# One divided attention unit instead of two, maxima turned by DMA, and a new order

### Which function is being tuned?

```python
x = x + attention(layernorm(x))          # per head: causal softmax(q k^T / sqrt(8)) v, then @ Wo.T + bo
h = layernorm(x)
logits = h @ gate_w.T
sel, rw = argmax(logits), sigmoid(max(logits))
for e in range(8):
    xs = h * (rw * (sel == e))[:, None]
    out = out + (xs @ w_up[e].T * silu(xs @ w_gate[e].T)) @ w_down[e].T
x = x + out
```

### What was edited?

Only unit 7 is divided by query tile; unit 6 is done whole, so its slots run 6, 7.0, 7.1. Its columns and its number of slots (seven) stay; it has one split, one turn and one gather instead of two each. Unit 7's maxima are turned by a DMA transpose and no longer by TensorE and ScalarE. The bias of set 2 (keys and queries of the late half) is added by GpSimd and no longer by VectorE, and the copies of set 0's high parts are made by GpSimd and no longer by ScalarE. VectorE makes other gather and row copies than before. The table of priorities is new.

```diff
-SPLIT = (UNITS - 2, UNITS - 1)
+SPLIT = (UNITS - 1,)
...
-M_BY_PE = {0, 1, 2, 3, 7}
+M_BY_PE = {0, 1, 2, 3}
...
-POOL_SPLITS, POOL_BIAS, ACT_FANS, ACT_HI, ACT_MID, ACT_FAN_HI = {2}, set(), {0, 1, 2}, {1}, set(), {0}
-DVE_COPIES = {('gather', 6, 1), ('gather', 7, 0), ('gather', 7, 1), ('k_rows', 0, 0, 1)}
+POOL_SPLITS, POOL_BIAS, ACT_FANS, ACT_HI, ACT_MID, ACT_FAN_HI = {2}, {2}, {0, 1, 2}, {1}, set(), set()
+DVE_COPIES = {('gather', 1, 0), ('gather', 5, 0), ('gather', 7, 1), ('k_rows', 0, 0, 0), ('q_rows', 0, 0)}
...
-ADJUST = {('mean', 0): 89.46, ('own', 0): 30.29, ('values_in', 0): 99.39, ('values_in', 1): 145.87, ('bias_q', 0): 154.62,
...
+ADJUST = {('mean', 0): 109.27, ('keys', 0): -82.68, ('keys', 1): -65.1, ('q_turn', 0, 0): -100.84, ('rest', 1): 39.33,
...
```

More of the change, by code:

```diff
@@ new lines @@
+ADJUST = {('mean', 0): 109.27, ('keys', 0): -82.68, ('keys', 1): -65.1, ('q_turn', 0, 0): -100.84, ('rest', 1): 39.33,
+    ('rows', 0, 2): 106.04, ('piece', 0, 0, 0): -136.52, ('piece', 0, 2, 0): -83.01, ('max', 0, 2, 0): -7.3,
+    ('split', 0, 0): 94.39, ('split', 1, 0): 127.74, ('piece', 2, 0, 0): -355.39, ('max', 2, 1, 0): 8.01,
+    ('piece', 2, 2, 0): -348.89, ('piece', 4, 0, 0): -548.47, ('piece', 4, 0, 1): -369.5, ('piece', 4, 1, 0): -453.23,
+    ('piece', 4, 1, 1): -424.29, ('piece', 4, 2, 0): -471.74, ('piece', 4, 2, 1): -575.48, ('piece', 4, 3, 0): -428.7,
+    ('piece', 4, 3, 1): -458.44, ('piece', 5, 0, 0): -257.68, ('piece', 5, 0, 1): -222.03, ('piece', 5, 1, 0): -242.68,
+    ('piece', 5, 1, 1): -286.59, ('piece', 5, 2, 0): -191.2, ('piece', 5, 2, 1): -323.56, ('piece', 5, 3, 0): -310.81,
+    ('piece', 5, 3, 1): -321.7, ('piece', 6, 0, 0): -189.12, ('piece', 6, 0, 1): -154.97, ('piece', 6, 1, 1): -232.24,
+    ('piece', 6, 2, 0): -67.3, ('piece', 6, 2, 1): -126.23, ('piece', 6, 3, 0): -119.59, ('piece', 6, 3, 1): -65.88,
+    ('piece', 7, 0, 0): -88.47, ('piece', 7, 1, 0): -76.32, ('piece', 7, 2, 0): 84.46, ('piece', 7, 3, 0): 40.85,
+    ('load', 0): 65.92, ('values', 1): 168.06, ('load', 18): -99.67, ('exp', 21, 0): -153.19, ('load', 22): -100.94,
+    ('exp', 22, 0): 27.9, ('load', 24): 16.85, ('values', 25): 352.56, ('exp', 27, 1): -139.93, ('values', 27): -183.88,
+    ('values', 36): 51.66, ('weigh', 0, 1): -79.56, ('route', 0): -160.61, ('tanh', 0): -111.1, ('expert', 0, 0): 22.62,
+    ('expert', 0, 1): 35.94, ('down', 0): 22.46, ('base', 1): 187.6, ('weigh', 1, 0): 73.62, ('weight', 1): 33.77,
+    ('down', 1): 189.65, ('base', 2): 173.19, ('weigh', 2, 0): 258.16}
```

### What did one profiled run look like?

How to read it: one execution, slowest core, us unless ns; L and a number is a source line. 1 busy time by engine, 2 the same in 40 slices (tenths; PEclk the granted TensorE clock), 3 DMA queues, 4 the chain that set the end, 5 groups by cost and what they waited for, 6 DMA issues and landing times.

```text
span 103.1 us, 4176 instructions; the slowest of 8 cores (102.1 to 103.1 us)
## 1 busy us (share of the span) xinstructions
PE 95.5 (93%) x1807; PEld 64.7 (63%) x1807; DVE 72.0 (70%) x155; ACT 59.4 (58%) x138; POOL 23.6 (23%) x59
## 2 busy tenths in 40 slices
PE   5989999789789999999999999999999999899990
PEld 3769997555345645543355485677688677688790
DVE  5138699999997999999988535695863510465751
ACT  5001077663239788789696997923594978224110
POOL 7506708999211001000100103002000100303000
PEclk9999999999999999999999999999999999999999
DMA  1937200079999500200040100001000100000001
GB/s 13 240 132 198 114 0 3 0 143 105 186 198 194 104 6 6 54 6 0 6 51 0 32 0 6 0 6 25 0 6 9 48 3 6 0 6 0 0 0 51
DMA packets 12098, 5.06 MB, mean 49 GB/s; under 512 B 11184, under 2 KB 11568, under 8 KB 12080
## 3 DMA queue, kind: packets, MB, share of 16 engines
q1 hardware_dynamic: 11936, 4.53, 24.3%
q10 hardware_dynamic: 144, 0.26, 0.8%
HBM read 1.78 MB, written 0.26 MB: 20 GB/s over the span
## 4 chain that ended last, share of the span: by engine, by line
PE 64%; DVE 21%; DMA 5%; POOL 4%; issue 3%; ACT 1%; POOLq 0%; DVEq 0%
PE ps L1326 17%; PE ps L1295 10%; DVE low_top L1050 9%; PE ps L1412 8%; PE ps L1266 8%; DMA front_f<-front 5%; PE ps L1424 4%; DVE top_p L1048 2%; POOL rstd L710 2%; PE ps L1159 2%; PE ps L1353 2%; PE ps L1305 2%; PE ps L1405 2%; DVE tok L1008 1%; PE ps L1390 1%
## 5 line engine op out<-in xcount | busy, mean ns | idle before, releaser
L887 ACT ACTIVATE prob<-ps 128x512 f32<-128x512 f32 (+2 forms) x80 | 39.7, 567 | 7.8 <-PE ps L1295 4.8
L1048 DVE TENSOR_REDUCE top_p<-ps 128x2 f32<-128x1024 f32 (+3 forms) x32 | 31.2, 1020 | 6.9 <-PE ps L1266 4.7
L1326 PE MATMUL ps<-prob,v_all 128*9 128x128 f32 (+3 forms) x480 | 22.8, 295 | 0.2 <-DVE sums L1039 0.2
L1266 PE MATMUL ps<-rows 48*64 48x512 bf16 (+3 forms) x192 | 16.1, 340 | 2.0 <-DVE low_top L1050 1.1
L1295 PE MATMUL ps<-rows_m,rows 50*64 50x128 bf16 (+3 forms) x480 | 16.1, 232 | 0.4
L1159 PE MATMUL ps<-still 128*128 128x256 bf16 x89 | 13.4, 305 | 1.2 <-DVE still L931 1.2
L1295 PEld LDWEIGHTS ps<-rows_m,rows 50*64 50x64 bf16 x480 | 9.4, 106 | 8.0 <-ACT prob L887 3.1
L1326 PEld LDWEIGHTS ps<-prob,v_all 128*9 128x9 f32 x480 | 9.3, 89 | 5.9 <-issue 1.4
L790 POOL CAST tok<-low_top 128x8 bf16<-128x8 f32 (+1 forms) x10 | 2.1, 212 | 43.9 <-DVE low_top L1058 39.1
L1050 DVE TENSOR_REDUCE low_top<-ps 128x2 f32<-128x256 f32 (+3 forms) x16 | 11.9, 817 | 0.0
L1159 PEld LDWEIGHTS ps<-still 128*128 128x128 bf16 x89 | 9.4, 110 | 3.7 <-DVE still L931 1.2
(11 more groups left out here) (125 smaller groups left out, 125.8 us busy)
## 6 DMA issues: line engine op xcount, KB each, us to landing
expert_f<-experts SPq DMA_DIRECT2D x1, 768.0 KB, 5.1
front_f<-front SPq DMA_DIRECT2D x1, 384.0 KB, 5.5
table_f<-table SPq DMA_DIRECT2D x1, 329.0 KB, 6.0
x_sb<-x ACTq DMA_DIRECT2D x1, 256.0 KB, 5.7
out<-y SPq DMA_DIRECT2D x1, 128.0 KB, 1.7
out<-y SPq DMA_DIRECT2D x2, 64.0 KB, 1.6
rows<-tok SPq DMA_TRANSPOSE x6, 4.7
rows_m<-tok SPq DMA_TRANSPOSE x4, 2.7
```

The costliest lines, as they stand in the source:

```text
L887: a_.activation(prob[:, i % NB, r, 0:2 * cols], ps[:, PLACE["load", i][r], 0:2 * cols], ACT.Exp, scale=SCALE).then_inc(done[signal(e)], 1)
L1048: v.tensor_reduce(top_p[:, n, :, j, a], scores, AX.X, ALU.max).then_inc(done[signal(e)], 1)
L1266: last = mm(ps[half:half + Q, to[r], 0:keys], query_rows(held, n)[:, j, half:half + Q], key_rows(held, u, KB * a, keys // P)[:, :, s, :], ...
L1326: last = mm(ps[32 * g:32 * g + VCOLS, BANK_V, q0:q0 + cols], v_all[:, j, u * GH + g, :], prob[:, i % NB, r, at + s * cols:at + (s + 1) * c ...
```

### How fast was the old version?

| what | before |
|---|---|
| median of 3 runs | 105.76 us (105.74 to 106.14) |
| profiled execution, its own time | 105.23 us |
| its span (slowest core) | 103.1 us |
| granted TensorE clock, all slices | 1.00 |
| TensorE busy | 95.5 us (93%) |
| VectorE busy | 72.0 us (70%) |
| ScalarE busy | 59.4 us (58%) |
| GpSimd busy | 23.6 us (23%) |
| 20 to 30 us: TensorE / VectorE / ScalarE busy | 8.43 / 10.00 / 3.71 us |
| 40 to 50 us, likewise | 9.89 / 9.71 / 8.67 us |
| 80 to 90 us, likewise | 9.40 / 2.89 / 7.24 us |
| TensorE busy, 95 to 103 us | 5.68 us of 8 |

### What happened to the run time?

Slower: a run takes 1.3% more time than it did.

| | before | after |
|---|---|---|
| median | 105.95 us (4 runs) | 107.56 us (4 runs, 107.15 to 109.35) |
| ratio | | 1.0127, 95% interval 1.0079 to 1.0176 |
| profiled execution, its own time | 105.23 us | 107.54 us |
| its span (slowest core) | 103.1 us | 105.6 us |
| spans of the eight cores | 102.1 to 103.1 us | 103.9 to 105.6 us |

The account below looks back on a forecast made before the run. VectorE was taken to bound about 12 to 29 us, TensorE 30 to 89 us, then a dependent chain of some 12 us. Terms -0.5, -0.3 and +0.2 us sum to -0.6, giving 105.2 us, range 103.9 to 106.5 us.

Parts of the forecast that it names:

- the first stage: About 12 to 29 us, VectorE the limit: without set 2's biases its maxima start about 0.5 us earlier.
- The three terms of the sum: Priced changes over the whole kernel: -0.5 us from 12 to 29 us, -0.3 to 89 us, +0.2 after the last gather.
- the middle: From 30 to 89 us, TensorE full: about 0.6 us of its work saved, of which fillers may eat half.
- the tail: Chain of some 12 us after the last gather: feed 1, with four slots beside it, adds 0 to 0.5 us.
- GpSimd is idle there: Where set 2's biases stood on the chain, GpSimd idled 3.47 us, so it should take them without delaying set 2.
- The DMA transpose of the last maxima: For unit 7: maxima found at 80.7 us, transpose 2.3 to 3.6 us, load not wanted before about 84 us.
- the way to a loss: Last maxima's transpose late, TensorE waits about 1 us, feed 1 crowds the end by 0.5 us: 106.6 us.

### Why was the prediction wrong?

The prediction was 105.2 us, faster by 0.6 us; it came out 107.56 against 105.95 us. The main cause of the loss is a late and long DMA transpose in the first stage. On VectorE the new order puts a maximum ahead of the last subtraction for which the transposes of the key and query rows wait, and that subtraction takes 0.96 instead of 0.42 us beside GpSimd's work. The transpose of unit 3's rows is issued 0.75 us later and takes 5.7 instead of 3.9 us, its rows land 2.5 us later, and VectorE, the engine that sets the pace there, is idle for 1.2 us. With one such swap of a maximum and the subtraction made in the kernel before, and nothing else, the time rose by 1.0% (107.38 against 106.5 us). The new first stage in front of the old rest took 106.97 us (the kernel before 105.96 beside it), and with the swap undone in it 106.01 us (106.5 beside it).

It is not the only cause. With the swap undone in the changed kernel itself the time fell only to 107.0 us (1.0086 of before, where the changed kernel had 1.0127): the transpose was on time (3.9 us), but the first load by key still came 0.47 us later than before, as 19 fillers instead of nine stood ahead of unit 3's scores, and the order behind it costs time by itself, 0.67% with the old first stage in front.

The three terms of the sum were -0.5, -0.3 and +0.2 us. In the traces, counted from the first matmul on the input, the first stage measured +1.1 us up to the first load by key, the middle +0.4 us up to the end of the last gather, and the tail +0.1 us.

- **VectorE is spared 0.94 us of bias, so the maxima start 0.5 us earlier.** This is the step that failed. The first maximum did start earlier, by 1.0 us (12.55 instead of 13.56 us after the first matmul on the input), but mostly because it had been moved ahead of the subtraction: with the subtraction first again, in the changed kernel or in its first stage alone, it started at 13.36 us, so the spared biases were worth 0.2 us there and not 0.5. And the start of the maxima was the wrong mark: after the eighth of them VectorE needs rows that come by DMA, and what sets those is the end of the last subtraction. The sum held no term for the transposes of rows and none for the order of VectorE's operations ahead of them. It also counted a gather more on VectorE, which makes three in both kernels.
- **GpSimd is idle there, so it takes the biases at no cost.** Half wrong. GpSimd was idle, VectorE was not: its query biases of sets 0 and 1 grew from 0.48 to 1.39 us beside GpSimd's bias, and its last subtraction from 0.42 to 0.96 us beside GpSimd's cast. Against that another subtraction, 0.90 us beside the cast before, fell to 0.29 us. With the biases of set 2 put back on VectorE the kernel took 109.68 us, since GpSimd's later work then moved onto two other operations, which took 1.00 and 1.87 us instead of 0.45 and 0.58. The page "SBUF — State Buffer" of the Trainium skill, section "Who interferes with whom", has VectorE and GpSimd share one pair of ports that is held for a whole instruction, and has a VectorE operation with two inputs from SBUF contend with a GpSimd operation that reads there. By that rule the stretched operations should end just behind GpSimd's; the trace agrees: VectorE's ended at 15.80 and 21.71 us, GpSimd's at 15.45 and 21.50.
- **The middle saves 0.3 us, as one gather and turns of 0.22 us leave TensorE.** The turns did shrink, from 0.66 to 0.33 us of TensorE's time behind the first load by key, but the sum of all its jobs there grew from 69.27 to 69.75 us. With the new rest alone, behind the old first stage, the kernel was 0.67% slower. In place of the saving stand waits: the loads by key took 14.38 us instead of 13.83, one of them behind seven exponentials in a row on ScalarE. How much of this is the undivided unit 6 and how much the new order, no run separates.
- **The DMA transpose of the last maxima just fits, and the way to a loss is that it lands late and TensorE waits 1 us.** Neither: in the new order unit 7's maxima are complete at 72.7 us instead of 80.7 us, and their last transpose is issued at 73.5 us, 9.6 us before the load that uses it. The fear was of the right kind of operation at the wrong place.
- **The tail costs 0 to 0.5 us more.** Right: 11.55 against 11.49 us from the start of the last gather to that of the last `y`. Feed 1's expert products filled the gaps behind the last gather as before.

The clock took a further share on some cores. In the changed kernel's trace two cores were granted 1.2 GHz instead of 2.4 for 3.4 us. Windows of one of them (us, busy time of TensorE, its weight loads, VectorE, ScalarE, GpSimd, with counts, then the granted clock as a share of full speed, DMA share and GB/s):

```profile
27.00:29.40 2.40, 1.90 (x48) 1.00 (x51) 2.12 (x4) 0.37 (x1) 0.85 (x5) 0.99 0.77 154
29.40:32.80 3.40, 3.40 (x46) 1.65 (x38) 3.11 (x4) 1.31 (x3) 0.46 (x2) 0.50 1.28 205
32.80:36.00 3.20, 3.19 (x86) 1.77 (x79) 2.49 (x4) 2.75 (x7) 0.46 (x2) 1.00 1.53 166
```

The fall comes right behind the stretch in which TensorE waited for the late rows (1.24 us busy of 2 between 26 and 28 us on this core; a core with 1.17 of 2 between 27 and 29 us kept its clock). This core ends 98.8 us after its first matmul on the input, where the median core needs 98.3. The page "TensorE: Matmul & The Clock Gate" of the Trainium skill, section "What's actually happening", names the same two levels of the clock; the trace agrees, with a granted share of 0.50 in the second window and 1.00 in the third. In the kernel before's trace no core fell.

That the wait causes the fall was not tested by itself. Some core had a mean granted clock of 0.984 or less in every execution of the four kernels whose trace has the long transpose (22 in all), and in none of the 16 of the two with the new first stage and the subtraction first. But so it had in 14 of 29 executions of the kernel before, whose transpose is on time in its trace. In the later of its two series the executions with a fall took 0.7 us more than those without (106.64 against 105.93 us, medians), in the earlier one 0.3 us more (106.19 against 105.88). If the same holds for the changed kernel, 0.3 to 0.7 us of its 1.6 us are the clock's; that is an estimate, from executions that were not sorted by a cause.

### What carries over to other kernels?

When a change moves work off the busiest engine, look for the operation on it that others wait for through a DMA, and ask whether that operation, not the next big block, comes earlier; work put ahead of it may be paid again behind the DMA, here with interest. An engine that is idle is not free if its operations hold up the busy one: check what VectorE runs in the same microseconds. And where a scheduler laid the order out, compare the new order of each engine around such a point before pricing the work, the fillers too.

### What did the runs show of the hardware?

- A DMA transpose of the same rows took 3.84 to 3.94 us on every core when it was issued up to 13.9 us after the first matmul on the input (the kernel before, the old first stage with the new rest, and the two kernels with the new first stage and the subtraction first), and 5.3 to 5.9 us when issued at 14.2 us or later (the changed kernel, its first stage with the old rest, the changed kernel with the biases back on VectorE, and the kernel before with the swap), though a second transpose followed 1.6 us behind it in all of them. So in the kernel before 0.6 us of delay at the issue, by the swap alone, went with 2.3 us of delay at the landing. Why is open: the DMA's packets ran at the same rate in both, but in the long case they paused 4.0 us after the issue, before the first transpose was complete, and in the short case some 0.5 us later, behind it. No run was made on it.
- Within one load by key, 0.5 to 0.9 us passed between two starts of TensorE on 6 of 8 cores in the trace of the new first stage with the subtraction first, on 4 of 8 in that of the changed kernel with the subtraction first, and on none in those of the kernel before and of the changed kernel. The trace of the kernel before with the swap has such stops on 3 cores, and those of the old first stage with the new rest and of the changed kernel with the biases back on one each. In the changed kernel with the subtraction first they fell in a stretch where transposes kept the DMA engines busy (79% between 35 and 36.5 us on one core), but these were as busy in the changed kernel, which had no stop (87% between 36 and 37.5 us on the same core). The profile names no releaser, and the cause was not tested.
